# Attention preparation spread over the heads of the chunk before, and other load order, in a transformer layer on 8 cores

## The edit

`att_prep` becomes a list of items, and the items of `att_prep(1)` are taken from that list during `att_heads(0)`, two per key tile; the first query projection of the second chunk is made in the last head pair. The planner no longer leaves out waits between transfers of one queue. The key and value weights are loaded alternately, each in a slot of its own. Where the first chunk's feed-forward net ends, `emit_guw_dma(0)` is called ahead of the additions; the call at the start of the second chunk stays.

```diff
             if t.src == eng and not t.queue and eng == "t":
-                continue
-            if queue is not None and t.queue and t.src == queue:
                 continue
             if t.queue:
                 t = Tok(t.src, self.qcnt[t.src], True)
...
+        def load_weights_bf16_pair(jobs):
+            for pc in range(16):
+                for j, (dsrc, dstT, dstB) in enumerate(jobs):
+                    slot = j % 2
+                    st = tsc[:, slot * 512:(slot + 1) * 512]
...
+                    E_("y", lambda y, d=st, s=src: y.dma_start(d, s),
+                       writes=[bTS[slot]], queue="qt%d" % slot)
+                    E_("v", lambda v, d=dst, s=st: v.tensor_copy(d, s),
+                       reads=[bTS[slot]], writes=[dstB[pc // 2]])
...
-            load_weights_bf16(dwk, wqb, bWQ)
-            load_weights_bf16(dwv, wob, bWO)
+            load_weights_bf16_pair([(dwk, wqb, bWQ), (dwv, wob, bWO)])
...
-                def att_prep(ci):
-                    C = half * 2 + ci
+                def att_prep_items(ci):
...
-                    stats_chunk(xcols, 6, bXH)
-                    rowmath_r(bPS[6], PS[6][0:1, :], PS[6][64:65, :], LN_EPS_PRE, 0.0)
-                    bcast_f32(6, rowa, bROWA)
-                    E_("v", lambda v: v.tensor_copy(mub[:], PS[6][:]),
-                       reads=[bPS[6]], writes=[bMUB])
-                    bcast_f32(6, rowb, bROWB)
+                    items = []
+                    for dc, (xsl, xbuf) in enumerate(xcols):
+                        sl = dc % 2
+                        items.append(lambda xsl=xsl, xbuf=xbuf, sl=sl: stats_piece_ve(xsl, xbuf, sl))
+                        items.append(lambda dc=dc, sl=sl: stats_piece_mm(dc, sl, 6))
+                    items.append(lambda: rowmath_r(bPS[6], PS[6][0:1, :], PS[6][64:65, :],
+                                                   LN_EPS_PRE, 0.0))
+                    items.append(None)
+                    def _mu1():
+                        bcast_f32(6, rowa, bROWA)
+                        E_("v", lambda v: v.tensor_copy(mub[:], PS[6][:]),
+                           reads=[bPS[6]], writes=[bMUB])
+                    items.append(_mu1)
+                    items.append(None)
+                    items.append(lambda: bcast_f32(6, rowb, bROWB))
+                    items.append(None)
                     for dc in range(NDC):
...
+                        items.append(_z)
+                    return items
+
+                def att_prep(ci):
+                    for it in att_prep_items(ci):
+                        if it is not None:
+                            it()
+                    emit_qB(0, ci % 2)
...
-                def att_heads(ci, inject=()):
+                def att_heads(ci, inject=(), next_qB=None, inject_rate=1):
...
                                 elif tau < 4:
                                     emit_qB_stage(pr + 1, slot, tau)
-                            pop_inject()
+                            elif next_qB is not None and tau < 4:
+                                emit_qB_stage(0, next_qB, tau)
+                            for _r in range(inject_rate):
+                                pop_inject()
...
                 att_prep(0)
-                att_heads(0)
-                att_prep(1)
+                if _NOPREP:
+                    att_heads(0)
+                    att_prep(1)
+                else:
+                    att_heads(0, inject=att_prep_items(1), next_qB=1, inject_rate=2)
                 att_epilogue(0)
...
+                    if tf == 0:
+                        emit_guw_dma(0)
                     for d_ in range(NDC):
                         xsl = xh[:, d_ * 1024 + xcol: d_ * 1024 + xcol + 512]
```

More of the change, by code:

```diff
@@ L120 @@
 _NODEF = _os.environ.get("KMK_NODEF", "0") == "1"
+_NOPREP = _os.environ.get("KMK_NOPREP", "0") == "1"
 _LIMS = {"s": 0, "qkv_w": 0.2, "qkv_k": 0.4, "k2a": 0.45, "k2b": 0.5, "k2c": 0.55, "qkv_k2": 0.6, "qkv": 1, "attn0": 2, "half0": 3, "seq0": 4, "full": 99}
@@ L431, in load_weights_bf16 @@
                    reads=[bTS[slot]], writes=[dstB[pc // 2]])
+        def load_weights_bf16_pair(jobs):
[3 more added lines that the diff above has]
+                    st = tsc[:, slot * 512:(slot + 1) * 512]
+                    src = dsrc.ap()[:, pc * 512:(pc + 1) * 512]
+                    dst = dstT[:, pc * 512:(pc + 1) * 512]
+                    E_("y", lambda y, d=st, s=src: y.dma_start(d, s),
+                       writes=[bTS[slot]], queue="qt%d" % slot)
+                    E_("v", lambda v, d=dst, s=st: v.tensor_copy(d, s),
+                       reads=[bTS[slot]], writes=[dstB[pc // 2]])
         lim = _LIMS[_LIM]
@@ L562, in att_prep @@
                              for dc in range(NDC)]
-                    stats_chunk(xcols, 6, bXH)
-                    rowmath_r(bPS[6], PS[6][0:1, :], PS[6][64:65, :], LN_EPS_PRE, 0.0)
-                    bcast_f32(6, rowa, bROWA)
-                    E_("v", lambda v: v.tensor_copy(mub[:], PS[6][:]),
-                       reads=[bPS[6]], writes=[bMUB])
-                    bcast_f32(6, rowb, bROWB)
-                    for dc in range(NDC):
[L570 to L579, removed]
@@ L580, in att_prep @@
-                    emit_qB(0, slot)
+                    items = []
[5 more added lines that the diff above has]
+                                                   LN_EPS_PRE, 0.0))
@@ new lines, in att_prep_items, with _z @@
+                    items.append(None)
[7 more added lines that the diff above has]
+                    items.append(None)
+                    for dc in range(NDC):
+                        def _z(dc=dc):
+                            xsl = xh[:, dc * 1024 + xcol: dc * 1024 + xcol + 512]
+                            tslot = dc % 2
+                            tt = tsc[:, tslot * 512:(tslot + 1) * 512]
+                            zdst = zc_ap[slot][dc]
+                            E_("v", lambda v, a=xsl, d=tt: v.tensor_tensor(
+                                d, a, mub[:], AluOpType.subtract),
+                                reads=[bXH[dc][xcol // 512], bMUB], writes=[bTS[tslot]])
+                            E_("v", lambda v, d=zdst, a=tt: v.tensor_tensor(
+                                d, a, PS[6][:], AluOpType.mult),
+                                reads=[bTS[tslot], bPS[6]], writes=[zcB[slot][dc]])
+                        items.append(_z)
```

## What the kernel has to compute

```python
z = _layernorm(x)                                  # x: 16 x 2048 x 1024, f32
q, k, v = (einsum('bsd,hde->bhse', z, W) for W in (Wq, Wk, Wv))
s = where(causal, q @ k.T / 8, -inf)
heads = softmax(s) @ v
y = z + heads @ Wo
x = x + norm(y, eps=1e-3) * gamma + beta
z = _layernorm(x)
h = silu(z @ wg.T) * (z @ wu.T)                    # hidden 3072, weights int32 / 127
x = x + h @ wd.T
```

## The kernel as it stood

| quantity | value |
|---|---|
| time, median of 2 runs | 4200.29 us (4149.32 to 4251.26) |
| profiled execution, time | 4131.7 us |
| its span on the slowest core | 4130.0 us |
| spans of the 8 cores | 4090.7 to 4130.0 us |
| mean granted TensorE clock | 0.851 to 0.858 |
| busy: PE, DVE, ACT, POOL | 63%, 36%, 36%, 8% |
| chain that ended last: PE, DMA, DVE, ACT, issue | 31%, 19%, 18%, 17%, 11% |

### One profiled run, no edit

One profiled execution on the slowest core, in us unless ns is written; L12 is line 12 of the kernel. 1 busy time (PEld: TensorE's weight loads), 2 busy tenths in 40 slices (PEclk: granted clock), 3 DMA queues, 4 the chain that ended last, 5 costly groups with the idle time before them and its releaser, 6 DMA issues.

```text
span 4130.0 us, 44625 instructions; the slowest of 8 cores (4090.7 to 4130.0 us)
## 1 busy us (share of the span) xinstructions
PE 2590.0 (63%) x14236; PEld 1118.4 (27%) x14352; DVE 1487.4 (36%) x2815; ACT 1490.0 (36%) x1800; POOL 341.1 (8%) x644
## 2 busy tenths in 40 slices
PE   1455555677757557777715555657778575677777
PEld 0122222322323223322301222223333232233322
DVE  2533444442222441342135334444421224414421
ACT  0210324443336257333412103243433362573433
POOL 0000000012200000112200000000122000001122
PEclk6697678999979789998955976688999797899999
DMA  5102100257730000356751021002477300004676
GB/s 150 44 6 70 43 1 1 85 160 224 230 117 1 1 1 11 108 185 214 227 155 44 4 71 44 1 1 82 163 227 234 111 1 0 11 1 123 188 225 213
DMA packets 125730, 389.78 MB, mean 94 GB/s; under 512 B 14528, under 2 KB 14656, under 8 KB 125504
## 3 DMA queue, kind: packets, MB, share of 16 engines
q0 software_dynamic: 88064, 318.81, 24.5%
q1 hardware_dynamic: 37440, 68.12, 5.7%
HBM read 370.10 MB, written 16.78 MB: 94 GB/s over the span
## 4 chain that ended last, share of the span: by engine, by line
PE 31%; DMA 19%; DVE 18%; ACT 17%; issue 11%; SPq 1%; DVEq 1%; ACTq 1%; POOL 0%; POOLq 0%
ACT zr L712 10%; DMA wstag<-wd 6%; DMA wstag<-wu 6%; PE ps L952 5%; PE ps L949 4%; PE ps L589 3%; PE ps L521 3%; PE ps L477 2%; ACT wdbb L997 2%; PE ps L327 2%; PE ps L694 2%; PE ps L777 2%; DMA xh<-x 2%; PE ps L667 2%; DVE zr L720 1%
## 5 line engine op out<-in xcount | busy, mean ns | idle before, releaser
L712 ACT ACTIVATE zr<-ps,bbias 128x1024 bf16<-128x1024 f32 (+1 forms) x592 | 619.3, 1061 | 251.6 <-PE ps L697 203.4
L952 PE MATMUL ps<-zr,wubb 128*128 128x512 bf16 x1536 | 610.6, 398 | 93.1 <-ACT wubb L855 86.1
L949 PE MATMUL ps<-zr,wgbb 128*128 128x512 bf16 x1460 | 582.9, 399 | 92.7 <-DVE wgbb L853 92.6
L667 PE MATMUL ps<-zr,vb 128*64 128x512 bf16 (+3 forms) x1280 | 375.2, 364 | 239.1 <-DVE zr L720 153.6
L855 ACT ACTIVATE wubb<-wstag 128x1024 bf16<-128x1024 int32 x192 | 202.4, 1054 | 537.0 <-DMA wstag<-wu 457.9
L1006 PE MATMUL ps<-zr,wdbb 128*128 128x512 bf16 x1508 | 346.1, 378 | 76.2 <-ACT wdbb L997 74.5
L697 PE MATMUL ps<-qsb,kb 128*64 128x512 bf16 (+3 forms) x1280 | 370.3, 375 | 0.0
L694 PE MATMUL ps<-qsb,kb 128*64 128x512 bf16 (+3 forms) x1280 | 368.1, 373 | 0.0
L844 POOL DMA_DIRECT2D wstag<-wu x192 | 101.4, 528 | 3139.2 <-DVE zr L720 2223.3
L673 PE MATMUL ps<-zr,cbt 128*64 128x512 bf16 (+3 forms) x1280 | 355.5, 375 | 0.0
L348 PE MATMUL ps<-xst,cbt 128*64 128x512 bf16 x192 | 97.5, 524 | 361.1 <-DVE xst L341 360.0
(11 more groups left out here) (106 smaller groups left out, 3814.0 us busy)
## 6 DMA issues: line engine op xcount, KB each, us to landing
wstag<-wg POOLq DMA_DIRECT2D x192, 512.0 KB, 4.9
wstag<-wu POOLq DMA_DIRECT2D x192, 512.0 KB, 4.6
wstag<-wd POOLq DMA_DIRECT2D x192, 512.0 KB, 4.8
xh<-x SPq DMA_DIRECT2D x128, 256.0 KB, 7.1
o<-xh POOLq DMA_DIRECT2D x64, 256.0 KB, 3.3
tsc<-wk SPq DMA_DIRECT2D x32, 256.0 KB, 2.9
tsc<-wv SPq DMA_DIRECT2D x32, 256.0 KB, 2.8
tsc<-wq SPq DMA_DIRECT2D x32, 256.0 KB, 2.8
```

Of the source, the lines that this page charges most:

```text
L667: w=vsl, p=pap, st=first_av[ar0], tp=av_tp: t.matmul(d, w, p, start=st, stop=False, tile_position=tp, skip_group_check=True),
L712: E_("s", lambda s, d=pap, a=PSB[tslot2][:, 0:512 + n], b=bb: s.activation(d, a, ACT.Exp, bias=b, scale=0.125), reads=[bPS[2 * tslot2], bP ...
L949: E_("t", lambda t, dc=dc, w=wgsl, z=z3_ap[dc], d=PS[gB][:]: t.matmul(d, w, z, start=(dc == 0), stop=(dc == NDC - 1)), reads=[bWG[wsl], z3 ...
L952: E_("t", lambda t, dc=dc, w=wusl, z=z3_ap[dc], d=PS[uB][:]: t.matmul(d, w, z, start=(dc == 0), stop=(dc == NDC - 1)), reads=[bWU[wsl], z3 ...
```

## A guess before measuring

The change was taken to act between the first chunk's heads and epilogue, and in the loads of x. 4131.7 + 4 (moved preparation) + 40 (loads) gave about 4175 us, range 4090 to 4255 us.

## On the chip

Change in run time: +1.5%.

| quantity | before | after |
|---|---|---|
| median of all runs | 4142.32 us (10 runs) | 4226.29 us (11 runs) |
| lowest | 4129.69 us | 4186.14 us |
| ratio, after / before | | 1.0147, 95% interval 1.0116 to 1.0178 |
| span of the profiled execution, slowest core | 4130.0 us | 4184.5 us |

The change makes the kernel 1.5% slower, about 61 us (0.0147 x 4142). In some runs one die's clock is lower and the time longer; they are left out of every ratio (which is why 1.0147 gives 4203 us and not the median of all runs), and where the profiled execution was such a run, with the matmul one step later, only cores 0 to 3 are read.

What follows compares the result with a forecast made beforehand.

Steps and rivals of the forecast that it cites:

- the loads of x in turn: Loads of x before attention and key projection: each waits for the one before on its queue; +40 us over two sequences.
- +9 us ahead of the keys: Second half of x ahead of the key projection: waiting loads add +9 us in each of two sequences.
- The moved preparation: Second chunk's preparation, moved into first chunk's heads: four times, about 108 us off the path, about 112 back, +4 us.
- the rest: Row arithmetic, broadcasts, normalisation and query projection of one moved preparation, inside the heads: about 10 us.
- The paired weight loads and the extra gate/up load: Same pieces through the same two slots, and a gate/up load repeated after the additions: neither gains.
- the base of the sum: The 4131.7 us to which the forecast added +4 us for the move and +40 us for the loads.

## Looking back

### Why the prediction was right in its parts and wrong in its total

**The main cause: the loads of x in turn.** The forecast said that without the old rule a load waits for the other half of its row on the same queue, and that sixteen loads then need about 30 us instead of 19 ahead of attention (+11 us), +9 us ahead of the keys, +40 us in all, as both stretches occur in each of two sequences. The mechanism is shown: with the old rule put back for the loads of x alone the kernel took 1.0036 of the time before, instead of 1.0147; with that wait alone added to the kernel before it took 1.0119. The size was too small: sixteen loads went from 18.0 to 32.0 us, the four stretches in which the wait acts grew by 52.2 us together (15 us each instead of 11 ahead of attention, 11 instead of 9 ahead of the keys, mean of the cores), and the loads ahead of the later halves gave back 3.0.

The Trainium skill (DMA: Bandwidth & Descriptors, section on the anatomy of one DMA) gives a transfer a fixed 2.0 us plus its bytes over 436 GB/s, fitted for transfers issued from GpSimd; for 256 KB that makes an estimate of 2.6 us. The trace agrees for these loads issued from SyncE: 2.6 us at the least and 2.9 in the median when they wait for each other. By that fit most of a lone load is the fixed part. Issued without the wait, sixteen of them took 18.0 us in the trace, at 7.1 us each in the median, so they overlap. The same page (section on why a DMA increments its semaphore by 16) asks for one semaphore for each transfer in flight. Whether that would keep the two halves of a row apart without a wait between them is not shown; no run here tried it.

**The moved preparation is worth nothing.** The forecast took 108 us off the path and gave 112 back, +4 us. Measured: 111.3 off, 114.2 back, +2.9 us. The reason given was that the square of a statistics piece (one of eight blocks of 128 features) and its matmul stand in one step (one key tile of a head pair), so that TensorE holds the scores back until the square is done, 2 to 2.5 us for each piece. In the later half a step grew from 1.20 to 3.39 us, 2.2 us; in the first half a pair with four pieces grew from 10.8 to 18.1 us, 1.8 us a piece. There the total is right by luck in part: of about 30 us the eight pieces cost 15, not 18, and the rest 16, not 10. With the matmul one step after its square a step took 1.51 us and the kernel 1.0017 of the time before; with one item taken per step instead of two 1.0046. Both still hold the loads' 50 us, so the move as such is worth some 50 us when the order is right: an estimate, as no run had both the better order and the old rule.

**The paired weight loads and the extra gate/up load.** The forecast gave them nothing. With the load rule put back they and the move together leave 0.36%, 15 us, of which the stages of the profiled execution show 2.6 in the move and 5.9 in the heads of the second chunks. The stage that holds the paired loads then takes 316.1 us against 315.5, and what is left of the span, with the extra load in it, 2248.0 against 2246.6, so neither shows more than 2 us; no run had one of them alone.

**The step that failed: the base of the sum.** The forecast put its +44 us on the profiled execution's 4131.7 us and got 4175 us. That stands below the stated time before, 4200.29 us, the median of two runs of 4149.32 and 4251.26 us. So a sum that says slower by 1% came out as a time that says faster by 0.6%, and the kernel became slower by 1.5%. Ten runs put the kernel before at 4142.32 us; on that base the same terms give 4186 us, and with the terms as measured (21.9 + 27.3 for loads, 2.9 for the move, 7.4 for the heads of the second chunks, -3.0 for all else, 56.5 us) 4199 us, where the measured ratio of 1.0147 makes it 4203. The forecast should have named the change, or added it to the time that it was to be held against. Behind that, the term of the loads was too small, 40 us for 52.2.

**Not foreseen, and open.** The heads of the second chunks take 5.9 to 8.4 us longer in every version with the moved preparation (four stretches together) and 1.9 us less without it. Their code is the same, and the cores of one run differ by 7 to 11 us there, so the 1.9 us are nothing clear. In those of the later halves TensorE's granted clock fell from 0.910 to 0.892 (mean of the cores) as the time of each rose from 224.4 to 226.6 us; why it fell is open.

### What to carry to other kernels

When work is spread over the steps of an inner loop, put a producer and its consumer at least one step apart: an engine that works in order holds everything behind the consumer, here a step took 2.2 us more for a 0.62 us square. Before a planner's rule on waits is made stricter, look for loads that share a queue without sharing a buffer: here at most two of sixteen ran at a time, 32.0 us instead of 18.0. And add the terms of a forecast to the very time it will be held against.

### What the hardware showed that was not expected

The stalled steps also kept TensorE's clock low. Busy time in stretches of the later half's first head pair, columns as in the header row (PEclk is the granted clock); the kernel before:

```profile
core 0: us, PE busy (x) PEld busy (x) DVE busy (x) ACT busy (x) POOL busy (x), PEclk, DMA share, GB/s
1210.00:1231.00 21.00, 16.35 (x123) 7.62 (x121) 4.66 (x14) 13.10 (x13) 0.00 (x0) 0.88 0.00 1
```

The changed kernel:

```profile
1248.00:1291.00 43.00, 30.97 (x135) 11.54 (x134) 9.37 (x25) 19.75 (x25) 0.00 (x0) 0.55 0.00 1
```

With the matmul one step later, core 0:

```profile
1232.00:1261.00 29.00, 21.71 (x141) 9.63 (x139) 10.41 (x27) 18.74 (x25) 0.00 (x0) 0.85 0.01 1
```

With a wait of about 1 us in every step the mean granted clock was 0.55 of full speed, near the lower of its two levels (1.2 of 2.4 GHz), though matmuls are recorded as busy for 31 of the 43 us; without the waits it was 0.85 to 0.88. In all three kernels it stood at 0.50 in the preparation just ahead. In the kernel before it was at 1.00 from 1216 us on, six microseconds into the pair; in the changed kernel it came to 0.71 in 1248 to 1256 us and was back at 0.50 from 1256 to 1280 us. So a stall on TensorE can cost more than its own length: the score matmuls behind it took 0.63 us each here, where the mean over the kernel before is 0.37. How much of the 2.2 us a step is the clock's part was not measured.
